# Graph network on eight cores: the order of the loads for the attention stage, issued from the counting stage

**Profiler page.** The page is one execution under the profiler, slowest core; times in us unless marked ns, Lnnn a source line. Parts: engine busy times, 40 slices in busy tenths (PEclk is TensorE's granted clock), DMA queues, the critical chain, the costliest instruction groups (busy, mean ns, idle before and its releaser), DMA issues. The chain is left out here.

```text
span 1010.8 us, 15088 instructions; the slowest of 8 cores (998.8 to 1010.8 us)
## 1 busy us (share of the span) xinstructions
PE 887.7 (88%) x5764; PEld 548.8 (54%) x5764; DVE 809.9 (80%) x1223; ACT 675.3 (67%) x798; POOL 256.7 (25%) x134
## 2 busy tenths in 40 slices
PE   2999994484499999999999999999927999999988
PEld 2798893463144444444444444444414556766777
DVE  4677765698889999999989999999659656768752
ACT  3799991694876888888878888888342443354530
POOL 1111110000333424323332432333210031433320
PEclk9899997555699999999989999999968999999999
DMA  7488832755268878777786876866240002213001
GB/s 228 141 245 256 274 130 111 208 149 167 84 159 230 226 213 233 242 248 235 244 259 214 253 233 229 259 216 217 84 84 35 22 1 61 67 41 105 2 21 63
DMA packets 59512, 163.99 MB, mean 162 GB/s; under 512 B 5296, under 2 KB 28464, under 8 KB 55344
## 3 DMA queue, kind: packets, MB, share of 16 engines
q1 hardware_dynamic: 56848, 158.83, 50.2%
q0 software_dynamic: 2592, 4.20, 2.8%
HBM read 148.13 MB, written 19.07 MB: 165 GB/s over the span
## 5 line engine op out<-in xcount | busy, mean ns | idle before, releaser
L893 PE MATMUL c_p_u<-c_masked,wh 128*128 128x512 f32 x896 | 399.2, 600 | 10.7 <-DVE c_masked L1035 10.5
L893 PEld LDWEIGHTS c_p_u<-c_masked,wh 128*128 128x128 f32 x896 | 169.1, 192 | 214.1 <-issue 199.3
L955 ACT ACTIVATE c_prob<-c_y,exp_bias,bend_sign 128x1024 f32<-128x1024 f32 x128 | 155.6, 1235 | 64.3 <-DVE c_y L1022 49.3
L1035 DVE TENSOR_TENSOR c_masked<-c_prob,adjr 128x1024 f32<-128x1024 f32 x128 | 176.0, 1406 | 7.0 <-PE c_p_u L893 3.6
L850 POOL TENSOR_TENSOR c_acc<-c_acc,c_prob 128x1024 f32<-128x1024 f32 x48 | 117.7, 2453 | 228.4 <-DVE c_acc L850 183.7
L1022 DVE SCALAR_TENSOR_TENSOR c_y<-c_p_e,line_scale,c_y 128x1024 f32<-128x1024 f32 x128 | 157.8, 1272 | 3.6 <-ACT c_y L937 3.6
L937 ACT ACTIVATE c_y<-eb,relu_bias,relu_scale 128x1024 f32<-128x1024 f32 x128 | 153.1, 1233 | 1.1
L282 PE MATMUL a_pw<-a_wt_hi,a_hth 128*128 128x256 f16 x256 | 71.5, 279 | 5.1 <-ACT a_wh L245 2.6
L229 ACT ACTIVATE a_h<-a_xin,a_shift,a_rstd 128x256 f32<-128x256 f32 x128 | 66.1, 598 | 12.0 <-DVE a_shift L179 12.0
L282 PE MATMUL a_pw<-a_wt_lo,a_hth 128*128 128x256 f16 x256 | 71.4, 279 | 0.0
L282 PE MATMUL a_pw<-a_wt_hi,a_htl 128*128 128x256 f16 x256 | 71.4, 279 | 0.0
(11 more groups left out here) (357 smaller groups left out, 1630.6 us busy)
## 6 DMA issues: line engine op xcount, KB each, us to landing
adjr<-in_adj_t SPq DMA_DIRECT2D x128, 512.0 KB, 6.8
a_xin<-in_x SPq DMA_DIRECT2D x16, 1024.0 KB, 9.0
wh_dram<-a_wh SPq DMA_DIRECT2D x16, 1024.0 KB, 9.3
wh<-wh_dram SPq DMA_DIRECT2D x16, 1024.0 KB, 8.2
b_tb<-tau_dram SPq DMA_DIRECT2D x16, 512.0 KB, 5.4
eb<-e_dram SPq DMA_DIRECT2D x16, 512.0 KB, 8.5
c_rinv_all<-z_dram SPq DMA_DIRECT2D x16, 512.0 KB, 5.7
adjr<-in_adj SPq DMA_DIRECT2D x16, 512.0 KB, 3.7
```

What stands on the lines that cost most here:

```text
L893: mm = e.matmul(p_u[:, o, half(h)], w, p, start=(t == 0 and n < 2), stop=(t == T - 1 and n >= len(terms) - 2), skip_group_check=True)
L955: e.activation(prob[:, g % PR, :], y[:, g % YR, :], ACT.Exp, bias=shift[:, t, b:b + 1], scale=sg[:, t:t + 1]).then_inc(exp_done, 1)
L1035: e.tensor_tensor(masked[:, g % MR, :], prob[:, g % PR, :], adjr[:, g % ADJ, :], ALU.mult).then_inc(mask_done, 1)
```

**Old kernel.**

- median of 3 runs: 1010.02 us (1006.48 to 1059.21)
- the profiled execution: 1012.61 us, span of its slowest core 1010.8 us
- spans of the eight cores: 998.8 to 1010.8 us
- PE busy: 887.7 us (88%)
- DVE busy: 809.9 us (80%)
- ACT busy: 675.3 us (67%)
- DMA, mean: 162 GB/s
- b_signs (ACT): 50.8 us busy, 28.2 us idle before it, 27.9 of that for b_tb
- b_above (DVE): 53.4 us busy, 9.8 us idle before it, 9.7 of that for b_tb

**Task.**

```python
# layer 0: x is (16, 1024, 256), adj is (16, 1024, 1024)
h = jnp.maximum(_layernorm(x, axis=-1), 0.0)
Wh = jnp.einsum('bnf,of->bno', h, W)
ei = Wh @ a1
ej = Wh @ a2
att = ei[:, :, None] + ej[:, None, :]
att = _bn(att, g1, b1)                      # mean and variance over graphs and columns
att = jnp.where(att >= 0, att, ALPHA * att)
att = _bn(att, g2, b2)
att = jax.nn.softmax(att, axis=2)
att = att * adj
h_prime = jnp.einsum('bij,bjo->bio', att, Wh)
h_prime = _bn(h_prime, g3, b3)
x = x + jax.nn.elu(h_prime)
# layers 1 to 3: aggregation with an MLP, masked attention, graph convolution
```

**Change tried.** The store of the e rows is issued one threshold row earlier, after that of graph 2 and not of graph 3. The two value-row loads no longer follow it there: they are issued after the last threshold row, together with the e rows and the adjacency tiles. The order there is the first e row, the first adjacency tile, the first value row, three more tiles, the second e row, the second value row. Before it was the two e rows and then the four tiles.

```diff
-    TAUS, RING, MOM, AHEAD_AT = 3, 3, 8, 3
+    TAUS, RING, MOM = 3, 3, 8
...
-                if b == AHEAD_AT:
+                if b == TAUS - 1:
                     e.wait_ge(e_rows_ready, 1)
                     e.dma_start(e_dram, rows[:]).then_inc(e_stored, 16)
-                    for stored in wh_stored:
-                        e.wait_ge(stored, 16 * (B // 2))
-                    for q in range(2):
-                        load_wh(q)
             e.wait_ge(e_stored, 16)
-            for b in range(2):
-                load_e(b)
-            for g in range(ADJ):
+            for stored in wh_stored:
+                e.wait_ge(stored, 16 * (B // 2))
+            load_e(0)
+            load_adj(0)
+            load_wh(0)
+            for g in range(1, ADJ):
                 load_adj(g)
+            load_e(1)
+            load_wh(1)
```

**Estimate beforehand.** VectorE's comparisons were taken to pace the counting stage, with two waits for threshold loads on the path. Removing 1.17 + 6.26 = 7.4 us from 1010.0 gave 1002.6, predicted as 1003 us, range 998 to 1009.

**Effect.** Change in run time: -0.65%.

| | before | after |
|---|---|---|
| median of 6 runs each | 1008.21 us | 1001.10 us |
| ratio after to before | | 0.9935, 95% interval 0.9914 to 0.9957 |
| span of the profiled execution, slowest core | 1010.8 us (core 1) | 998.2 us (core 6) |
| b_above (DVE), idle before it | 9.8 us | 2.5 us |
| b_signs (ACT), idle before it | 28.2 us | 20.8 us |

The kernel is 0.65% faster, 6.6 us of 1008.2 (4.3 to 8.7 us by the interval). In some executions, one of the six on either side here, some cores were slower and the time was 5 to 6% longer; all ratios leave these out, and a kernel with too few others has none. The last row of the table is worked out from the timelines of all cores; it is called the stretch from here on.

What follows compares the result with a forecast made beforehand.

Steps and rivals of the forecast that it cites:

- both waits: Counting stage: VectorE idle 1.17 us before graph 3's comparisons and 6.26 us before graph 4's, for threshold loads; both expected to go.
- The saving and its way to the end: Counting through attention to the end: 7.4 us, all on the path, shifts everything behind it, as every engine's work stays the same.
- Threshold rows without the burst land in time: Counting stage: without the 2 MB, row loads of graphs 3 and 4 have 6.7 us to land, against a median of 5.4.
- The crowded loads at the end: After the last threshold load: about 5 MB take 18 us, end at 240, before attention at 247.3 us; if late, 1015 us.

**Why the prediction was right.**

**Main cause.** In the kernel before, two value-row loads of 1 MB each were issued into the queue of the threshold rows, right before the row of graph 4. That row landed only after 14.1 us, and VectorE, whose comparisons set the pace of the counting stage, stood idle for 6.26 us on the profiled core; a wait of 1.17 us for graph 3's row came before it. Moving just these two loads behind the last threshold row, with everything else as before, gave all 80 comparisons in one piece of 53.1 us, the stretch from the first comparison to attention fell from 75.0 to 68.3 us on average over the cores, and the kernel took 0.9943 of its time (0.9923 to 0.9963). The whole change gave 68.3 us and 0.9935 (0.9914 to 0.9957). The two can't be told apart, so the earlier e store and the new order of the last loads bring nothing measurable once the rows are out of the way. One part of the prediction's picture was too narrow: it put both waits down to the 2 MB in the threshold queue, but graph 3's row stood ahead of them in that queue. It was late all the same, on two of the eight cores (1.17 and 0.15 us): on the profiled core it was issued at 182.04 us, before the value rows at 183.82 us, and landed after 7.7 us. With the value rows moved behind the last threshold row no core waited for it. So loads that come behind a row in its queue can delay it too.

**The saving and its way to the end.** The prediction took both waits as lost time on the critical path and subtracted their sum, 7.4 us, from 1010.0 to get 1002.6 (forecast 1003). Measured were 1001.1 us and, by the ratio, 6.6 us less. On the slowest core of each profiled run the stretch went from 76.1 to 68.5 us, 7.6 us. The size was read from one core, though, and that was the one with the second-largest loss: the eight cores gained 4.2 to 8.5 us, 6.7 on average. Had another core been read, the forecast saving would have been anything between these, so that 7.4 us came so close is in part luck; the measured interval, 4.3 to 8.7 us, can't tell it from the mean. The two profiled executions differ by more, 1010.8 and 998.2 us on their slowest cores: of these 12.6 us 7.6 are the stretch, 3.3 an earlier first comparison (178.62 and 175.37 us) and 1.7 a shorter attention, and the last two are no larger than the differences between cores of one execution. The step held because what follows the counting did not grow: attention took 481.2 to 489.1 us per core before and 481.0 to 484.8 us after, with values of 481 to 487 us also in kernels whose last loads stood in the old order, and the layers behind it 270.0 and 269.8 us on average.

**Threshold rows without the burst land in time.** The forecast was that a median landing of 5.4 us fits into the 6.7 us that the three buffers leave. No core of the changed kernel waited between comparisons. But the margin is smaller than it looked: on the profiled core the rows issued one by one took 5.0 to 6.7 us, while the median of all rows was 3.8 to 4.2 us on cores 0 to 5. The slowest of them, 6.7 us, was the last row, with 5 MB of loads issued right behind it, and it used up the slack. In the kernel with one value row left early and the e store late the last row of one core took 8.6 us, and VectorE waited 1.98 us for it. Whether the loads behind it are the cause was not tried.

**The crowded loads at the end.** This step was mis-sized, without harm to the sum. The forecast had 5 MB asked for from 222 us on, moved at 283 GB/s in 18 us and ending at 240 us, 7 us ahead of attention. The last load, the second value row, was issued at 224.03 us and took 18.4 us. In the changed kernel, core 6, the loads of `wh` issued at 219.88 and 224.03 us:

```profile
L734 SPq DMA_DIRECT2D wh<-wh_dram x2: 677/704/730, 219.9 to 224.0; - x2
...
DMA to landing us min/median/max: 12.8/15.6/18.4
```

So it ended at 242.4 us, only 1.4 us ahead of attention's first instruction at 243.85 us (1.1 to 4.7 us over the eight cores); 5.2 MB in 23.4 us from the first issue at 218.98 us are 224 GB/s, beside threshold rows that were still landing. Nothing waited: the first value row landed at 232.7 us (219.88 + 12.8), 17 us before the first matmul that reads it, at 250.0 us, and the second is not read before graph 1. The new order was not needed for that. With both value rows at the very end, behind the e rows and all four tiles, the first of them was issued at 222.76 us and landed after 14.3 us, at 237.1 us, with the first matmul that reads it at 248.9 us, and the kernel was as fast.

**What the forecast did not see.** The e store may have had a share in the old wait. The loss here and below is what the stretch takes above 68.3 us. With the two value rows in their old place, issuing the store one row earlier cut the mean loss from 6.7 to 4.6 us; with one value row there, from 1.9 to 0.2 us. That is one execution of each, with some 4 us between the cores of one, and no time that was measured confirms it (ratio to the kernel before 0.9987, 0.9968 to 1.0007, for the store alone). How it would act stays open: the value rows start earlier where the store is out of the way (2.90 against 1.54 us ahead of graph 4's threshold row on the slowest cores), but in the kernel before the three cores with 2.42 us lost nearly as much, 6.4 us, as the five with 0.95 to 1.54 us, 6.8 us. In the full change such a share is hidden: with the value rows gone and the store still late, no core waited.

**How the loss grows.** It is not proportional to the bytes ahead. The first 1 MB was nearly free or cheap: a single value row left a loss of 0.2 us with the early store and 1.9 us with the late one, and the second added 4.4 or 4.8 us. This fits buffers that hide delays up to their slack, the 6.7 us that a row has to land in, so that only what is beyond is lost.

**Another queue.** Loading the value rows early from ScalarE's queue did not avoid the loss: 2.9 us of it were left, at a ratio of 0.9960, and then graph 3's row came late although no value row was ahead of it in its queue. The Trainium skill, "DMA: Bandwidth & Descriptors", section "Issuing engines are not separate DMA queues", says that loads from different issuing engines end up on the same 16 DMA engines and interleave there. The late row of graph 3 agrees with that. How much of the 6.7 us is order within the queue and how much is sharing between transfers stays open: issued from ScalarE once graph 0 was done, about where they stood in the old queue, the rows cost the stretch 3.5 us on average, but from 0.7 to 6.8 us by core.

**What to carry to other kernels.**

Large loads that are not needed for tens of us should not be issued into a paced stream of small loads: look in the timeline for the gap of the consumer and for what its queue issued just ahead of the late load, and move that behind the stream, in the order in which the next stage reads it. The gain is the wait that goes; look at it on every core before it is priced, as it was 4.2 to 8.5 us here. Small transfers can ride in the slack of the buffers (here about one load of 1 MB, at a loss of 0.2 to 1.9 us), so moving half of them may already bring most of the gain. And look at what the moved loads do to the last rows of the stream, behind which they now stand.

**What the hardware showed that was not expected.**

- A load issued on ScalarE's queue behind three sign operations of the same engine left with the first of them, at 177.10 us, while the last ended at about 180 us; it was so on all eight cores. With a wait on the semaphore of these signs it left after them, on the slowest core at 180.12 us, with the signs at 176.76 to 179.99 us. Where a load must not start early, it needs such a wait.
- While threshold rows were landing the DMA engines of core 6 were 89% busy at only 150 GB/s (190 to 200 us, changed kernel), and 92% busy at 294 GB/s while value rows and adjacency tiles moved (225 to 240 us). Core 0 moved 163 GB/s in the first of these windows at a busy share of 51%. So the busy share of DMA alone says little of the bytes that are moved; what makes the threshold rows slower on some cores was not tried.
- The issue of one and the same store of 64 KB took from 0.43 to 1.89 us of SyncE's queue on the eight cores of the kernel before.
